# Identity and head mask made on chip, and the first weights loaded in two transfers

## The chip, the cores and the metric

The kernel runs on the 8 cores of one Trainium2 chip. Each core computes one sequence of the batch, with its own copy of all weights in its memory, and no core waits for another. The metric is the device time of the slowest core, in microseconds (us). All times below are in us from the start of a core's span unless marked ns.

## The reference, cut to what matters

Eight residual blocks follow one another on a sequence of 128 rows by 128 columns: four attention blocks over a context, each followed by a feed-forward block, most of them a mixture of eight experts.

```
x = x + L0_attention(layernorm(x), ctx, ctx, in_proj_w, in_proj_b, out_w, out_b)
x = x + L0_experts(layernorm(x), ..., gens, ...)
x = x + L1_attention(layernorm(x), ctx, ctx, ...)
x = x + L1_experts(layernorm(x), ...)
x = x + L2_attention(layernorm(x), ctx, ...)
x = x + L2_quantised_ffn(layernorm(x), ...)
x = x + L3_linear_attention(layernorm(x), ctx, ...)
x = x + L3_experts(layernorm(x), ...)
```

The first attention has 16 heads of 8 columns: query = xn Wq + bq, keys = ctx Wk + bk, values = ctx Wv + bv, softmax over the keys, then an output projection. The first experts' result is rotated by the matrix exponentials of three generator matrices (gens), which depend on no activation.

## The kernel before

One program runs on each core; the order of each engine's work is written out by hand, and engines wait on named semaphores. SP (SyncE) issues all loads on one queue, in the order of lines 343 to 358: x, the context (transposed), the first weights (load_params(0): weights of query, keys and values of the first attention and their three biases), the constants without the causal masks, the generators, three bias rows, the second weights (load_params(1)), two more sets of weights, the first experts, the masks, the second experts, the last two sets of weights and the third experts. What load_params(n) brings is given by LOADS (line 41) and by the order of PARAM_COLS (line 32): the columns between two names of one wide array, for 128 rows.

The constants (line 31) hold a 128x128 identity, an index row 0 to 7 (iota8), a mask of 128x4 that tells which of the four heads of a group a column belongs to (mask4), a second indicator (ind16) and two causal masks. The identity is used to turn tiles on TensorE (turn_norm, line 1205), to add x to an accumulation and, in two copies made by VectorE at lines 801 and 802, for the maxima and the output weights. The head mask spreads the keys over four heads' columns: Km, written by VectorE in masked_keys (line 853) for the first attention and by GpSimd in in_group (line 408) later.

The start of the kernel, by engines:

- GpSimd fills ones, neghalf and other small tiles (lines 384 to 391), waits for the variance and raises it to the power -1/2 (deviation, line 375), then waits for the constants and the generators and starts the series for the matrix exponentials (lines 428 to 441).
- VectorE waits for x, takes its mean and variance, and writes the normalised row xn (line 749). In attention(0) it then waits for the constants (line 800), makes the two copies of the identity, and writes the masked keys.
- TensorE waits for ones, runs keep_clock(WARM), 12 matmuls of 128x128 on ones whose result no one reads, then in attention(0) multiplies keys and values (keys_values(0, 3), line 1197), waits for the constants, turns xn (line 1207), waits for ScalarE's copy of it, multiplies the query (line 1225), runs keep_clock(EARLY_FILL), 4 more such matmuls, and waits for the query's copy and the masked keys before the scores of four head groups (line 1240). In the profile an fp32 matmul is two instructions, so that 12 of them are 24. After the scores it multiplies the generators (product_half, line 1333), turns scores, and so on.
- ScalarE loads its table, copies the turned row, adds the bias to the query (line 569), and copies the values.

The experts (lines 1452 to 1553) hand their work on by three sets of semaphores, up_ps, h_ready and down_ps, one of each for each of the three expert layers.

Of the kernel before, what the change touches and what calls it, by code (L numbers as in the profile page):

```python
# [6 lines left out]
T, D = 128, 128  # L7
# [23 lines left out]
CONST_COLS = dict(ident=128, iota8=8, mask4=4, ind16=16, causal_q=128, causal_k=128)  # L31
PARAM_COLS = dict(
    l0_wq=128, l0_wk=128, l0_wv=128, l0_bq=1, l0_bk=1, l0_bv=1,
    l0_wo=128, ln_gamma=1, ln_beta=1, abel_w=128, l0_gate=8, l0_gate_b=8, l0_b2=128, gc_a=128, gc_m=128, gc_b=1,
# [6 lines left out]
LOADS = [("l0_wq", "l0_bv"), ("l0_wo", "gc_b"), ("l1_wq", "l1_gate"), ("l2_wq", "null_v"), ("l2_wg", "l2_wd"),  # L41
         ("l3_wq", "l3_b2")]
# [19 lines left out]
def build(nc, x_in, ctx_in, gens_in, consts_in, params_in, rows_in, moe0_in, moe1_in, moe2_in, out):  # L62
# [6 lines left out]
    with ctx:  # L69
# [41 lines left out]
        def row(name, lo=0, n=None):  # L111
# [3 lines left out]
        ident = const("ident")  # L115
# [155 lines left out]
        up_ps, h_ready, down_ps = [[sem(f"{n}{m}") for m in range(3)]  # L271
                                               for n in ("up_ps", "h_ready", "down_ps")]
# [50 lines left out]
        WARM, EARLY_FILL = 12, 4  # L323


        @block.sync
        def _(sp):
            def load_params(n):
                first, last = LOADS[n]
                lo, hi = PARAM_AT[first][0], sum(PARAM_AT[last])  # L330
                sp.dma_start(params[:, lo:hi], params_in[:, lo:hi]).then_inc(params_loaded[n], 16)

            def load_experts(m):
                for i in range(E // EXPERTS_PER_LOAD):
                    e = slice(EXPERTS_PER_LOAD * i, EXPERTS_PER_LOAD * (i + 1))
                    place, to = experts_of([moe0, moe1, moe2][m], m), e
                    if m == 2 and i >= E // EXPERTS_PER_LOAD // 2:

                        sp.wait_ge(down_ps[0], E)
# [26 lines left out]
        def _(pool):  # L366
# [18 lines left out]
            nc.gpsimd.memset(neghalf[:], -0.5).then_inc(neghalf_made, 1)  # L385
            nc.gpsimd.memset(magic[:], MAGIC).then_inc(ones_made, 1)
# [12 lines left out]
            def head_keys(K):  # L399

                pool.wait_ge(k_ready, K)
                pool.wait_ge(st_ps, GR * K)
                in_group(Km[:], kT[:, K]).then_inc(km_ready, 1)
                if K == 2:
                    pool.wait_ge(km_ready, 3)
                    in_group(Kmr[:], kT[:, K]).then_inc(km_ready, 1)

            def in_group(dst, src):

                return nc.gpsimd.tensor_tensor(dst.rearrange("p (s t) -> p s t", s=HG), src.unsqueeze(1).broadcast_to([D, HG, T]),  # L410
                                               const("mask4").unsqueeze(2).broadcast_to([D, HG, T]), ALU.mult)
# [16 lines left out]
            pool.wait_ge(consts_loaded, 16)  # L428
# [58 lines left out]
        def _(act):  # L487
# [10 lines left out]
            def keys_values(K, ps):  # L498
                act.wait_ge(kv_ps, K + 1)
# [12 lines left out]
            def attention(K):  # L512
# [87 lines left out]
            def experts(m):  # L600
# [15 lines left out]
                for e in range(E):  # L616
# [6 lines left out]
                    act.wait_ge(up_ps[m], e + 1)  # L623
                    if e >= RING:
                        act.wait_ge(down_ps[m], e - RING + 1)
                    if m == 1:
                        nc.scalar.activation(hg[:, e % RING], src[:, 0:256], ACT.Tanh, scale=0.5).then_inc(tanh_gate, 1)  # L627
                    else:
                        bias_at = sum(MOE_W[m][:2])
                        for c in range(CHUNKS[m]):  # L630
                            last = nc.scalar.activation(hs[:, e % RING, 128 * c:128 * (c + 1)], src[:, 128 * c:128 * (c + 1)],  # L631
                                                        ACT.Gelu, bias=expert(m, e)[:, bias_at + c:bias_at + c + 1])
                        last.then_inc(h_ready[m], 1)
# [70 lines left out]
        def _(dve):  # L704
# [14 lines left out]
            mask = const("mask4").unsqueeze(2).broadcast_to([128, HG, T])  # L719
# [209 lines left out]
            def experts(m):  # L929
# [24 lines left out]
                for t in range(E + (lag if m == 1 else 0)):  # L954
# [5 lines left out]
                    if e >= 0:  # L960

                        dve.wait_ge(down_ps[m], e + 1)
# [46 lines left out]
            def gated_first(t):  # L1009

                src = up_at(1, t)
                dve.wait_ge(tanh_gate, t + 1)
                if t >= RING:
                    dve.wait_ge(down_ps[1], t - RING + 1)
                gates[t] = signal(nc.vector.scalar_tensor_tensor(hg[:, t % RING], hg[:, t % RING], 1.0, src[:, 0:256], ALU.add,
                                                                 ALU.mult))

            def gated(t):
                dve.wait_ge(dchain, gates[t])
                nc.vector.tensor_tensor(hs[:, t % RING, 0:256], up_at(1, t)[:, 256:512], hg[:, t % RING], ALU.mult)\  # L1020
                    .then_inc(h_ready[1], 1)
# [29 lines left out]
            def gate_weights(m, first=None, second=None):  # L1051
# [11 lines left out]
                if m != 1:  # L1063
# [3 lines left out]
                    top = [s[:, 2:3], s[:, 3:4]]  # L1067
                for k in range(2):
# [111 lines left out]

            dve.wait_ge(x_loaded, 16)
# [12 lines left out]
        def _(pe):  # L1194
            mm = nc.tensor.matmul

            def keys_values(K, ps):
                wk, wv = par(f"l{K}_wk"), par(f"l{K}_wv")
                if K == 0:
                    pe.wait_ge(ctx_loaded, 16)  # L1200
                    pe.wait_ge(params_loaded[0], 16)
# [13 lines left out]
            def attention(K):  # L1215
                g = GR * K
                if K == 0:
                    keys_values(0, 3)
                    pe.wait_ge(consts_loaded, 16)
                turn_norm(2 * K)  # L1220
                if K:
                    keep_clock(1, 5)
                    scale_row(2 * K)
# [4 lines left out]
                if K == 0:  # L1228
                    keep_clock(EARLY_FILL)
# [98 lines left out]
                elif K == 0:  # L1328
# [11 lines left out]
                    pe.wait_ge(ident_made, 1)  # L1340
# [43 lines left out]
            def output_weights(K, ps, at):  # L1384
                pe.wait_ge(ident_made, 2)
# [66 lines left out]
            def experts(m):  # L1452
# [26 lines left out]
                def up(e):  # L1479
# [3 lines left out]
                    if e >= ring:  # L1483
                        pe.wait_ge(h_ready[m], e - ring + 1)
# [3 lines left out]
                    last.then_inc(up_ps[m], 1)  # L1488

                def down(e):  # L1490
# [7 lines left out]
                    pe.wait_ge(h_ready[m], e + 1)  # L1498
# [6 lines left out]
                    last.then_inc(down_ps[m], 1)  # L1505
# [114 lines left out]
            keep_clock(WARM)  # L1620
            attention(0)
# [120 lines left out]
```

## Time and profile before

| | |
|---|---|
| median of 3 runs (lowest to highest) | 127.77 us (127.54 to 127.99) |
| the profiled execution | 127.94 us |
| its span on the slowest core (core 1) | 125.9 us |
| spans of the eight cores | 124.8 to 125.9 us |
| TensorE busy | 116.3 us, 92% |
| VectorE, ScalarE, GpSimd busy | 57%, 48%, 20% |
| moved by DMA | 14.18 MB |

The span runs from the first to the last instruction of a core; the profiled time has 2.04 us around the longest span. A matmul counts as busy while it is in the pipeline, so 92% does not say that TensorE is at its peak. "The chain" is the work that ended last, followed back from the last instruction, at each step to what released it.

### The profile page before, as it was taken

Reading aid. Unit: us, or ns where it says so; the run is one execution under the profiler, and the core shown is the slowest. Engines: PE = TensorE matmul, PEld = TensorE weight load, DVE = VectorE, ACT = ScalarE, POOL = GpSimd, SP = SyncE. Lnnn points to the kernel's source line nnn. Section 1 sums busy time; section 2 is a strip of 40 time slices with the busy share of each in tenths; the row PEclk is TensorE's granted clock in tenths of the full one; section 3 lists DMA queues with packets and bytes.
Section 4 is the critical chain, followed back from the end, with each engine's and each line's share of the span. In section 5 each row is a group of like instructions: output and inputs, shape, how many; then the busy total and the mean of one; then the engine's idle time right before and its main releaser. Section 6 shows DMA issues by size and latency. Waiting matters only on the chain.

```text
span 125.9 us, 2849 instructions; the slowest of 8 cores (124.8 to 125.9 us)
## 1 busy us (share of the span) xinstructions
PE 116.3 (92%) x1087; PEld 102.5 (81%) x1087; DVE 71.8 (57%) x258; ACT 60.3 (48%) x179; POOL 25.7 (20%) x52
## 2 busy tenths in 40 slices
PE   6969997999999999999999989969989899999992
PEld 6856896899998789787799956757978877899991
DVE  0236447724566688553479884959864876341241
ACT  4021751576346899892057361640600344387550
POOL 3135953456002000100770004001000103000000
PEclk9999999999999999959999999999999999999999
DMA  2899999999999994000000000000000000000000
GB/s 44 137 285 298 318 293 309 356 278 308 351 330 317 303 337 172 10 5 0 0 5 0 3 0 3 5 0 0 5 0 0 0 0 0 5 0 3 0 0 23
DMA packets 3472, 14.18 MB, mean 113 GB/s; under 512 B 385, under 2 KB 1154, under 8 KB 2818
## 3 DMA queue, kind: packets, MB, share of 16 engines
q1 hardware_dynamic: 3458, 14.00, 35.1%
q8 instruction: 8, 0.13, 0.5%
q14 instruction: 6, 0.05, 0.2%
HBM read 13.93 MB, written 0.07 MB: 111 GB/s over the span
## 4 chain that ended last, share of the span: by engine, by line
PE 65%; DVE 16%; ACT 7%; issue 4%; DMA 4%; POOL 1%; SPq 1%; POOLq 0%; DVEq 0%
PE bank L1487 15%; PE bank L1504 11%; PE bank L1273 6%; ACT hs L534 5%; DMA params<-params_in 4%; PE bank L1414 4%; PE bank L1400 4%; PE bank L1248 3%; PE bank L1240 2%; DVE rinv L835 2%; PE bank L1212 1%; PE bank L1260 1%; PE bank L1324 1%; PE bank L1378 1%; PE bank L1207 1%
## 5 line engine op out<-in xcount | busy, mean ns | idle before, releaser
L1400 PE MATMUL bank<-ones 128*128 128x128 f32 x168 | 24.5, 295 | 1.0 <-POOL ones L384 1.0
L1400 PEld LDWEIGHTS bank<-ones 128*128 128x128 f32 x168 | 22.8, 211 | 1.1 <-POOL ones L384 1.0
L1487 PE MATMUL bank<-xnT,moe 128*128 128x128 f32 x160 | 21.8, 278 | 0.3 <-DVE xnT L745 0.3
L1487 PEld LDWEIGHTS bank<-xnT,moe 128*128 128x128 f32 x160 | 19.5, 192 | 0.7 <-DVE xnT L745 0.7
L631 ACT ACTIVATE hs<-bank,moe 128x128 f32<-128x128 f32 x48 | 13.9, 367 | 8.4 <-PE bank L1487 8.4
L1504 PE MATMUL bank<-moe,hs 128*128 128x128 f32 x120 | 16.6, 277 | 0.3 <-DVE hs L1020 0.3
L1504 PEld LDWEIGHTS bank<-moe,hs 128*128 128x128 f32 x120 | 14.8, 192 | 0.7 <-DVE acc L976 0.4
L378 POOL TENSOR_TENSOR rstd<-veps,neghalf 128x1 f32<-128x1 f32 x7 | 3.9, 554 | 43.1 <-DVE veps L732 43.1
L976 DVE SCALAR_TENSOR_TENSOR acc<-bank,wgt,acc 128x128 f32<-128x128 f32 x16 | 5.6, 349 | 10.2 <-PE bank L1504 10.1
L488 ACT ACTIVATE early<-bank 128x384 f32<-128x384 f32 (+1 forms) x9 | 4.2, 467 | 5.6 <-PE bank L1414 2.5
L1414 PE MATMUL bank<-early 128*128 128x128 f32 x48 | 6.7, 283 | 0.0
L1414 PEld LDWEIGHTS bank<-early 128*128 128x128 f32 x48 | 5.8, 191 | 1.0 <-issue 1.0
L488 ACT ACTIVATE xnT<-bank 128x128 f32<-128x128 f32 x3 | 0.8, 278 | 11.9 <-PE bank L1207 11.9
L1273 PE MATMUL bank<-Ex,Vz 128*32 128x128 f32 x96 | 6.3, 300 | 0.2 <-ACT Ex L580 0.2
L826 DVE TENSOR_REDUCE negmb<-bank 128x4 bf16<-128x512 f32 x8 | 5.0, 684 | 2.5 <-PE bank L1240 2.5
L835 DVE RECIPROCAL rinv<-bank 128x128 f32<-128x128 f32 x3 | 2.9, 958 | 5.8 <-PE bank L1273 5.8
L580 ACT ACTIVATE Ex<-bank 128x512 f32<-128x512 f32 x8 | 4.3, 597 | 3.3 <-PE bank L1260 3.3
L1273 PE MATMUL bank<-Ex,Oz 128*32 128x128 f32 x96 | 5.8, 294 | 0.0
L1248 PEld LDWEIGHTS bank<-qT,Km 32*128 32x128 f32 x96 | 5.0, 186 | 1.0 <-issue 0.7
L534 ACT ACTIVATE hs<-bank,negF 128x128 f32<-128x128 f32 x16 | 5.6, 402 | 0.4 <-DVE negF L876 0.4
L1248 PE MATMUL bank<-qT,Km 32*128 32x128 f32 x96 | 5.7, 279 | 0.0
L627 ACT ACTIVATE hg<-bank 128x256 f32<-128x256 f32 x8 | 3.1, 384 | 5.4 <-PE bank L1487 5.4
(312 smaller groups left out, 218.7 us busy)
## 6 DMA issues: line engine op xcount, KB each, us to landing
moe<-moe_in SPq DMA_DIRECT2D x4, 1028.0 KB, 21.6
moe<-moe_in SPq DMA_DIRECT2D x4, 768.0 KB, 22.4
moe<-moe_in SPq DMA_DIRECT2D x4, 514.0 KB, 13.0
params<-params_in SPq DMA_DIRECT2D x1, 1100.0 KB, 27.5
params<-params_in SPq DMA_DIRECT2D x1, 802.0 KB, 9.7
params<-params_in SPq DMA_DIRECT2D x1, 768.0 KB, 26.1
params<-params_in SPq DMA_DIRECT2D x1, 455.0 KB, 7.2
early<-gens_in SPq DMA_DIRECT2D x1, 384.0 KB, 5.7
```

The source lines that it names most:

```text
L488: copy = lambda dst, src: nc.scalar.activation(dst, src, ACT.Copy)
L534: last = nc.scalar.activation(Ein[:, T * h:T * (h + 1)], bank[S_BANKS[1][r]][:, T * (h % HG):T * (h % HG + 1)], ACT.Exp, bias=negF[:, h:h ...
L631: last = nc.scalar.activation(hs[:, e % RING, 128 * c:128 * (c + 1)], src[:, 128 * c:128 * (c + 1)], ACT.Gelu, bias=expert(m, e)[:, bias_a ...
L826: nc.vector.tensor_reduce(negmb[:, K // 2, HG * r:HG * (r + 1)], bank[S_BANKS[K][r]][:].rearrange("p (s t) -> p s t", s=HG), AX.X, ALU.max ...
L835: link(nc.vector.reciprocal(rinv[:], sums_at(K)))
L976: nc.vector.scalar_tensor_tensor(into, down_at(m, e), w, x[:] if e == 0 else before, ALU.mult, ALU.add).then_inc(acc_done[m], 1)
L1248: mm(bank[ST_BANKS[K][r]][:, cols], Km[rr, cols], qT[rr, K // 2], start=K < 2 and s == 0, stop=True, skip_group_check=True)
L1273: return mm(dst[tile], left, Ex[:, T * h:T * (h + 1)], start=first, stop=True, skip_group_check=True)
L1400: mm(bank[ps][:, 0:128], ones[:], ones[:], start=True, stop=True)
L1414: last = mm(bank[ps + a][:, 128 * k:128 * k + 128], left[:, 1 - a, k, :], right[:, a, k, :], start=True, stop=True)
L1487: last = mm(up_at(m, e)[:, cols], expert(m, e)[:, cols], xnT[:, n], start=True, stop=True)
L1504: last = mm(down_at(m, e), left, right, start=c == 0, stop=c == CHUNKS[m] - 1)
```

## The change

The identity leaves the constants. GpSimd makes it right after the first two fills, by a selection over the tile of ones that keeps the diagonal (affine_select). The head mask leaves them too: VectorE makes it before it waits for x, by a reduction over the identity. The waits for the constants ahead of the turning, of the two copies and of GpSimd's series become waits for ident_made, which is counted up four times (identity, mask, two copies). What is left of the constants ahead of the masks, 24 columns, is loaded behind the second weights, and VectorE waits for it where it first reads the index row.

The first weights become two transfers: query, keys and two biases (258 columns, 129 KB), and directly behind them, at the place of the constants, the weights of the values alone (128 columns, 64 KB). The bias of the values moves to the second weights.

TensorE's order at the start changes: warm-up of 9 matmuls, turning of the row, 3 filling matmuls, then the wait for the context and the first weights, keys, query, wait for the values' weights, values (into bank 6), 2 filling matmuls, scores. The values are copied from bank 6 before the generators' product writes there. The three sets of the experts' semaphores become one of each, counted on through the layers.

```diff
-CONST_COLS = dict(ident=128, iota8=8, mask4=4, ind16=16, causal_q=128, causal_k=128)
+CONST_COLS = dict(iota8=8, ind16=16, causal_q=128, causal_k=128)
 PARAM_COLS = dict(
-    l0_wq=128, l0_wk=128, l0_wv=128, l0_bq=1, l0_bk=1, l0_bv=1,
+    l0_wq=128, l0_wk=128, l0_bq=1, l0_bk=1, l0_wv=128,
+    l0_bv=1, l0_wo=128, ...
-LOADS = [("l0_wq", "l0_bv"), ("l0_wo", "gc_b"), ...
+LOADS = [("l0_wq", "l0_bk"), ("l0_bv", "gc_b"), ...
+         ("l3_wq", "l3_b2"), ("l0_wv", "l0_wv")]
+FIRST_VALUES = 6
...
-        WARM, EARLY_FILL = 12, 4
+        WARM, EARLY_FILL, LATER_FILL = 9, 3, 2
...
             sp.dma_start(ctxT[:], ctx_in).then_inc(ctx_loaded, 16)
             load_params(0)
-            sp.dma_start(consts[:, 0:masks], consts_in[:, 0:masks]).then_inc(consts_loaded, 16)
+            load_params(FIRST_VALUES)
             sp.dma_start(gen, gens_in).then_inc(gens_loaded, 16)
             sp.dma_start(rows[:], rows_in).then_inc(rows_loaded, 16)
             load_params(1)
+            sp.dma_start(consts[:, 0:masks], consts_in[:, 0:masks]).then_inc(consts_loaded, 16)
             load_params(2)
...
             nc.gpsimd.memset(neghalf[:], -0.5).then_inc(neghalf_made, 1)
+            pool.wait_ge(ones_made, 1)
+            nc.gpsimd.affine_select(ident, ones[:], pattern=[[-1, 128]], base=0, channel_multiplier=1,
+                                    compare_op=ALU.is_equal, fill=0.0).then_inc(ident_made, 1)
...
-            pool.wait_ge(consts_loaded, 16)
+            pool.wait_ge(ident_made, 1)
             pool.wait_ge(gens_loaded, 16)
...
-                        act.wait_ge(km_ready, 1)
-                        values_copied(0, 3)
+                        act.wait_ge(kv_ps, 2)
+                        copy(V[:, 0], bank[6][:, 0:128]).then_inc(v_ready, 1)
...
                 if K == 0:
-                    dve.wait_ge(consts_loaded, 16)
                     nc.vector.tensor_copy(identb[:], ident).then_inc(ident_made, 1)
...
+                    dve.wait_ge(ident_made, 4)
                     masked_keys()
...
+                dve.wait_ge(consts_loaded, 16)
                 for k in range(2):
                     last = nc.vector.tensor_scalar(eq[:, k], const("iota8"), ...
...
+            dve.wait_ge(ident_made, 1)
+            nc.vector.tensor_reduce(mask4[:], ident.rearrange("p (k s d) -> p s k d", k=GR, s=HG), AX.XY,
+                                    ALU.add).then_inc(ident_made, 1)
             dve.wait_ge(x_loaded, 16)
             attention(0)
...
             def attention(K):
                 g = GR * K
+                turn_norm(2 * K)
                 if K == 0:
-                    keys_values(0, 3)
-                    pe.wait_ge(consts_loaded, 16)
-                turn_norm(2 * K)
-                if K:
+                    keep_clock(EARLY_FILL)
+                    pe.wait_ge(ctx_loaded, 16)
+                    pe.wait_ge(params_loaded[0], 16)
+                    mm(bank[3][:, 0:128], par("l0_wk"), ctxT[:], start=True, stop=True).then_inc(kv_ps, 1)
+                else:
...
                 if K == 0:
-                    keep_clock(EARLY_FILL)
+                    pe.wait_ge(params_loaded[FIRST_VALUES], 16)
+                    mm(bank[6][:, 0:128], ctxT[:], par("l0_wv"), start=True, stop=True).then_inc(kv_ps, 1)
+                    keep_clock(LATER_FILL)
...
                     pe.wait_ge(gens_loaded, 16)
+                    pe.wait_ge(v_ready, 1)
                     product_half(gen, gen, 6, 0).then_inc(gen_ps, 1)
-                    pe.wait_ge(v_ready, 1)
...
-                    last.then_inc(up_ps[m], 1)
+                    last.then_inc(up_ps, 1)
...
             keep_clock(WARM)
+            pe.wait_ge(ident_made, 1)
             attention(0)
```

## Rows read from the trace of the kernel before

**Rows 1.** The page, the chain that ended last: shares of the span by engine.
```profile
PE 65%; DVE 16%; ACT 7%; issue 4%; DMA 4%; POOL 1%; SPq 1%; POOLq 0%; DVEq 0%
```

**Rows 2.** The chain in order of time, to 9.55: start us, us, what.
```profile
1.64 5.18 DMA params<-params_in
...
6.95 0.46 PE bank L1202 x2
7.41 0.22 PE bank L1203 x2
7.63 0.18 PE bank L1207
...
7.83 0.29 ACT xnT L488
...
8.16 0.49 PE bank L1225 x2
8.65 0.89 PE bank L1400 x8
```

**Rows 3.** Timeline of core 1: start us, us, engine, line, operation, count [idle before].
```profile
0.88 0.10 POOL L385 MEMSET neghalf<- 128x1 f32 x1
...
0.99 5.12 PE L1400 MATMUL bank<-ones 128*128 128x128 f32 x24 [0.99 <-POOL ones L384]
...
2.10 0.43 SPq L347 DMA_DIRECT2D consts<-consts_in  x1
...
2.82 0.29 DVE L724 BATCH_NORM_STATS2 bn<-x 128x6 f32<-128x128 f32 x1 [2.82 <-DMA x<-x_in]
...
4.26 0.35 DVE L749 TENSOR_SCALAR xn<-x,mv,rstd 128x128 f32<-128x128 f32 x1 [0.73 <-POOL rstd L378]
...
8.40 0.51 POOL L431 TENSOR_SCALAR early<-early 128x384 f32<-128x384 f32 x1 [4.18 <-DMA early<-gens_in]
...
8.69 0.37 ACT L569 ACTIVATE qT<-bank,params 128x128 f32<-128x128 f32 x1 [0.58 <-PE bank L1225]
...
9.48 1.14 PE L1240 MATMUL bank<-Km,qT 32*128 32x512 f32 x8
```

**Rows 4.** DMA issues of core 1: count, KB, us from issue to landing.
```profile
params<-params_in SPq DMA_DIRECT2D x1, 193.5 KB, 5.2
...
consts<-consts_in SPq DMA_DIRECT2D x1, 78.0 KB, 5.3
...
ctxT<-ctx_in SPq DMA_DIRECT2D x1, 64.0 KB, 3.2
```

**Rows 5.** The cores: span and mean granted clock.
```profile
core 0: 124.8 us, clock 1.000
core 1: 125.9 us, clock 0.986
...
core 7: 125.2 us, clock 0.986
```

**Rows 6.** Timeline of core 7 (core 0's line is the same): the first scores.
```profile
8.76 1.14 PE L1240 MATMUL bank<-Km,qT 32*128 32x512 f32 x8
```

**Rows 7.** Windows of core 0, then core 7: us, TensorE busy, PEclk, DMA share, GB/s.
```profile
53.00:56.00 3.00, 2.40 (x48) 1.00 0.02 5
...
53.00:56.00 3.00, 2.97 (x36) 0.50 0.02 5
```

**Rows 8.** Groups of GpSimd by shape, core 1: busy us, mean ns, idle before.
```profile
L378 POOL TENSOR_TENSOR rstd<-veps,neghalf 128x1 f32<-128x1 f32 x7 | 3.9, 554 | 43.1 <-DVE veps L732 43.1
...
L439 POOL TENSOR_TENSOR early<-early,consts 128x384 f32<-128x384 f32 x1 | 1.7, 1728 | 0.1
...
L397 POOL COPY Vz<-V 128x128 f32<-128x128 f32 x3 | 0.9, 289 | 0.1
```

**Rows 9.** Window of core 1: us, TensorE busy, PEclk, DMA share, GB/s.
```profile
4.50:6.00 1.50, 1.50 (x10) 1.00 0.76 169
```

**Rows 10.** Timeline of core 4: the masked keys.
```profile
7.75 0.75 DVE L856 SCALAR_TENSOR_TENSOR Km<-bank,params,consts 128x512 f32<-128x512 f32 x1 [0.30 <-PE bank L1203]
```

More of the change, by code:

```diff
@@ L28 @@
 Y2 = (857 - 58 * ROOT) / 630
-CONST_COLS = dict(ident=128, iota8=8, mask4=4, ind16=16, causal_q=128, causal_k=128)
+CONST_COLS = dict(iota8=8, ind16=16, causal_q=128, causal_k=128)
 PARAM_COLS = dict(
-    l0_wq=128, l0_wk=128, l0_wv=128, l0_bq=1, l0_bk=1, l0_bv=1,
-    l0_wo=128, ln_gamma=1, ln_beta=1, abel_w=128, l0_gate=8, l0_gate_b=8, l0_b2=128, gc_a=128, gc_m=128, gc_b=1,
+    l0_wq=128, l0_wk=128, l0_bq=1, l0_bk=1, l0_wv=128,
+    l0_bv=1, l0_wo=128, ln_gamma=1, ln_beta=1, abel_w=128, l0_gate=8, l0_gate_b=8, l0_b2=128, gc_a=128, gc_m=128, gc_b=1,
     l1_wq=128, l1_wk=128, l1_wv=128, l1_wo=128, l1_bq=1, l1_bk=1, l1_bv=1,
@@ L39 @@
     l3_wq=512, l3_wo=512, lnq_g=512, lnq_b=512, lno_g=4, lno_b=4, l3_gate=8, l3_gate_b=8, l3_b2=128)
-LOADS = [("l0_wq", "l0_bv"), ("l0_wo", "gc_b"), ("l1_wq", "l1_gate"), ("l2_wq", "null_v"), ("l2_wg", "l2_wd"),
-         ("l3_wq", "l3_b2")]
+LOADS = [("l0_wq", "l0_bk"), ("l0_bv", "gc_b"), ("l1_wq", "l1_gate"), ("l2_wq", "null_v"), ("l2_wg", "l2_wd"),
+         ("l3_wq", "l3_b2"), ("l0_wv", "l0_wv")]
+FIRST_VALUES = 6
 ROW_COLS = dict(l0_bo=128, l1_bo=128, abel_b=128)
@@ L113, in row @@
             return rows[:, at + lo:at + (width if n is None else lo + n)]
-        ident = const("ident")
+        ident = sb("ident", [128, 128])[:]
+        mask4 = sb("mask4", [128, HG])
         identb = sb("identb", [128, 128], bf16)
@@ L270, in build @@
         lg_ps, gap_ready, gap_done = sem("lg_ps"), sem("gap_ready"), sem("gap_done")
-        up_ps, h_ready, down_ps = [[sem(f"{n}{m}") for m in range(3)]
-                                               for n in ("up_ps", "h_ready", "down_ps")]
+        up_ps, h_ready, down_ps = [sem(n) for n in ("up_ps", "h_ready", "down_ps")]
         abel_ps, abel_ready, xres_ready, y_ready, yT_ps, yT_ready, r_ps, gz_ready, tanh_ready = [sem(n) for n in (
@@ L337, in load_experts @@
                     if m == 2 and i >= E // EXPERTS_PER_LOAD // 2:
-                        sp.wait_ge(down_ps[0], E)
+                        sp.wait_ge(down_ps, E)
                         place, to = experts_of(moe0, 2), slice(e.start - E // 2, e.stop - E // 2)
@@ L401, in head_keys @@
                 pool.wait_ge(k_ready, K)
+                pool.wait_ge(ident_made, 4)
                 pool.wait_ge(st_ps, GR * K)
@@ L410, in in_group @@
                 return nc.gpsimd.tensor_tensor(dst.rearrange("p (s t) -> p s t", s=HG), src.unsqueeze(1).broadcast_to([D, HG, T]),
-                                               const("mask4").unsqueeze(2).broadcast_to([D, HG, T]), ALU.mult)
+                                               mask4[:].unsqueeze(2).broadcast_to([D, HG, T]), ALU.mult)
             def linear_context():
@@ L498, in keys_values @@
             def keys_values(K, ps):
-                act.wait_ge(kv_ps, K + 1)
+                act.wait_ge(kv_ps, K + 2)
                 if K == 1:
@@ L622, in experts @@
                     src = up_at(m, e)
-                    act.wait_ge(up_ps[m], e + 1)
+                    act.wait_ge(up_ps, E * m + e + 1)
                     if e >= RING:
-                        act.wait_ge(down_ps[m], e - RING + 1)
+                        act.wait_ge(down_ps, E * m + e - RING + 1)
                     if m == 1:
@@ L632, in experts @@
                                                         ACT.Gelu, bias=expert(m, e)[:, bias_at + c:bias_at + c + 1])
-                        last.then_inc(h_ready[m], 1)
+                        last.then_inc(h_ready, 1)
                     if m == 0 and e == 0:
@@ L717, in signal @@
                 return steps[0]
-            mask = const("mask4").unsqueeze(2).broadcast_to([128, HG, T])
+            mask = mask4[:].unsqueeze(2).broadcast_to([128, HG, T])
             def layer_norm(n):
@@ L960, in experts @@
                     if e >= 0:
-                        dve.wait_ge(down_ps[m], e + 1)
+                        dve.wait_ge(down_ps, E * m + e + 1)
                         if e and not (m == 0 and e >= LATE):
@@ L1013, in gated_first @@
                 if t >= RING:
-                    dve.wait_ge(down_ps[1], t - RING + 1)
+                    dve.wait_ge(down_ps, E + t - RING + 1)
                 gates[t] = signal(nc.vector.scalar_tensor_tensor(hg[:, t % RING], hg[:, t % RING], 1.0, src[:, 0:256], ALU.add,
@@ L1020, in gated @@
                 nc.vector.tensor_tensor(hs[:, t % RING, 0:256], up_at(1, t)[:, 256:512], hg[:, t % RING], ALU.mult)\
-                    .then_inc(h_ready[1], 1)
+                    .then_inc(h_ready, 1)
             gates = {}
@@ L1198, in keys_values @@
                 wk, wv = par(f"l{K}_wk"), par(f"l{K}_wv")
-                if K == 0:
-                    pe.wait_ge(ctx_loaded, 16)
-                    pe.wait_ge(params_loaded[0], 16)
                 mm(bank[ps][:, 0:128], wk, ctxT[:], start=True, stop=True)
@@ L1339, in attention @@
                     last.then_inc(gen_ps, 1)
-                    pe.wait_ge(ident_made, 1)
                     less_maxima(0)
@@ L1384, in output_weights @@
             def output_weights(K, ps, at):
-                pe.wait_ge(ident_made, 2)
+                pe.wait_ge(ident_made, 4)
                 pe.wait_ge(params_loaded[K + 1], 16)
@@ L1483, in up @@
                     if e >= ring:
-                        pe.wait_ge(h_ready[m], e - ring + 1)
+                        pe.wait_ge(h_ready, E * m + e - ring + 1)
                     for c in range(w1 // 128):
@@ L1497, in down @@
                             pe.wait_ge(acc_done[m], e - ring + 1)
-                    pe.wait_ge(h_ready[m], e + 1)
+                    pe.wait_ge(h_ready, E * m + e + 1)
                     for c in range(CHUNKS[m]):
@@ L1504, in down @@
                         last = mm(down_at(m, e), left, right, start=c == 0, stop=c == CHUNKS[m] - 1)
-                    last.then_inc(down_ps[m], 1)
+                    last.then_inc(down_ps, 1)
                 def router_turned():
```

## The prediction

> **What bounds the kernel now.** I read the page first: in the chain that ended last DMA holds 4% [rows 1]. The next view, the chain in order of time, shows what that 4% is: one transfer, the first weights, 5.18 us from issue at 1.64 to landing at 6.82 [rows 2]. As 5.18 / 125.9 is 4.1%, no other transfer is waited for on the chain. The loads bind at the start, and nowhere else.
>
> The chain then shows what follows the landing: keys, values, the turning of the normalised row (which needs the identity), its copy by ScalarE, the query and eight filling matmuls [rows 2]; the scores begin at 9.48 [rows 3]. Before 6.95 TensorE only ran its warm-up, 24 matmuls from 0.99 to 6.11, although the normalised row was there at 4.26 + 0.35 = 4.61 [rows 3]. It could not be turned: the identity came with the constants, issued at 2.10 [rows 3] and landing 5.3 later, at 7.4 [rows 4]. The row was 2.8 us old by then. At the other end, the query's copy is done at 8.69 + 0.37 = 9.06 [rows 3], so 0.42 us of the filling lies on the path.
>
> Does a shift at the start reach the end? The cores answer it. Core 7 starts its scores at 8.76 [rows 6] and spans 125.2; core 1 starts them at 9.48 and spans 125.9 [rows 3, 5]: 0.72 later, 0.7 longer. Core 0 also starts at 8.76, its line reads as core 7's, but it spans 124.8 [rows 5]; in 53 to 56 it is granted clock 1.00, where core 7 has 0.50, the 1.2 GHz level [rows 7]. That loss of 0.4 us lies late and most likely hits the slowest core of either kernel, so I leave it in. Otherwise what is won before the scores is won at the end, one to one.
>
> **The change, part by part.** *Identity and mask.* One GpSimd selection over 128x128 follows the fills of ones and of the small tile, which end at 0.88 + 0.10 = 0.98 [rows 3]. No row shows this operation. The nearest, a 128x128 copy on that engine, takes 0.29, and the longest GpSimd row, over three times the elements and two inputs, 1.73 [rows 8]; the lower bound is the 128x1 fill, 0.10 [rows 3]. I take 0.55, nearer to the copy: ready at 1.53. The mask is a VectorE reduction over 128x128, taken as long as the statistics over that size, 0.29 [rows 3]: done at about 1.9. VectorE's next work waits for x until 2.82 [rows 3], so both cost nothing. With 1.73 the mask ends near 3.1 and the row is 0.3 late, still far ahead of the weights. They can't gain anything either, as the row waits for x.
>
> *What leaves the path.* Turning (0.18), copy (0.29) and their hand-overs [rows 2] now run from 4.83: the warm-up of 9 has 18 matmuls at 5.12 / 24 = 0.213, so it ends at 0.99 + 3.84, after the row's 4.61 [rows 3]. Three fills add 6 x 0.213 = 1.28 at most, and TensorE is free at about 6.3. VectorE's two copies of the identity move from behind the constants to behind the row; at 0.29 each they end near 5.2, and the masked keys no longer queue behind them.
>
> *First weights smaller.* 193.5 KB become 129; the 64 KB of the values' weights are a transfer of their own directly behind. When does the smaller one land? No gain is one bound (128 rows go through the queue as before): 6.82. The other is a straight line between ctx, 64 KB in 3.2 us, and the 193.5 KB in 5.2 us [rows 4]: 4.2 us for 129 KB, or 5.84. Between these I go by the pace: from 4.5 to 6.0 the engines moved 169 GB/s [rows 9], so 64.5 KB less are 0.39 us, landing at 6.43. That is a middle value, and both ends stay in the range. The Trainium skill (DMA: Bandwidth & Descriptors, Specifications) speaks for less: it gives a limit of about 358 GB/s for a core, by which an estimate is 0.18 us and the forecast 0.2 us higher. The trace stands at half of that in this stretch, so the row decides.
>
> *Path of the keys after the landing at L:* wake 0.13 (6.82 to 6.95), two matmuls 0.46 [rows 2]; hand-over to VectorE 0.12, an estimate (core 1's values end at 7.63 [rows 2], and core 4, with the same times on TensorE, starts its masked keys at 7.75, having waited for just that [rows 10]); masked keys 0.75 [rows 10]; hand-over 0.05. Scores at L + 1.51. *Path of the query:* L + 0.59, two matmuls 0.22, 0.05, copy 0.37 [rows 2, 3]: L + 1.23. *TensorE's own path:* the values' weights land D later; wake 0.13, two matmuls 0.22, and four fills at 0.89 / 8, 0.45 [rows 2]: L + D + 0.80. The transfer now in that place, the constants of 78 KB, landed 0.58 after the first weights (7.40 less 6.82); by that 64 KB take 0.48. Up to 0.71 is free, so the keys are last.
>
> Scores at 6.43 + 1.51 = 7.94 in place of 9.48: **1.54 us less.** Next late would be the generators. Their product follows 1.14 of scores [rows 3], at 9.08; they had landed before 8.40, when GpSimd began on them [rows 3], and 78 KB fewer now lie ahead of them. Even with L at 5.84 they are wanted only at 8.49. The new wait ahead of that product, for the copy of the values, is met: ScalarE makes it behind the query, by L + 1.55, under the scores, and what queues behind it there is the product's own copy.
>
> *Edits at nothing.* SP issues four transfers ahead of the generators, as before. The small constants behind the second weights add one issue, 0.43 or so [rows 3], to all later loads, which no one on the chain awaits (the 4%). Their index row is first read by the first experts' gate, whose logits come behind the whole first attention; without that cover it would cost a transfer's few us there. The bias of the values rides with the second weights and is used beside them. One count in place of three for the experts changes names, not events.
>
> *Sum.* The profiled execution took 127.94: span 125.9 [rows 5] and 2.04 around it. With 1.54 less, 126.40. It stood 0.17 over the median of 127.77, so on the median the forecast is 126.2.
>
> **The rivals.** *(a) The transfer can't be shortened.* It lands at 6.82 as now, since the rows are as many, and the values' weights at the constants' 7.40: TensorE's path gives 8.20, the keys' 8.33, a gain of 1.15 and 126.6. For it: the engines run at half pace just then, whatever the size.
>
> *(b) The selection is slow; the other side.* VectorE's statistics, and so the row, stand behind it. It is free up to 2.82 less 0.29, 0.05 and 0.98: 1.5 us. Past that the row slips one for one. From the row's end to the scores lie 0.05, turning 0.18, six fills 0.67, keys 0.22, then 0.12, 0.75 and 0.05, in all 2.04; the scores stand at 9.48 again when the row ends at 7.44, 2.83 later than now, at a selection of 4.3 us. Any longer is slower than before: 5.5 us give 127.77 + 1.2 = 129.0. Against it: no GpSimd row is over 1.73, and the seven powers on 128x1, the engine's first arithmetic among them, have a mean of 0.554 [rows 8], which a first use with microseconds of loading would have lifted. The Trainium skill (GPSIMD Engine Reference, Instruction dispatch) says that the first call of a freshly loaded kernel pays some 6 us; an estimate from that page is 129.5. No run here shows such a load, and whether this operation needs one is open.
>
> *(c) The clock.* The warm-up shrinks. Were TensorE at its 1.2 GHz level when the scores begin, dense work would run at 0.213 a matmul in place of 0.111 [rows 2, 3]; over a stretch as long as the one of rows 7, 3 us, half is lost, 1.5 us: about 127.7, no change. Against it: warm-up, turning and fills are 25 matmuls to 6.3 at most, as 24 to 6.11 now, and after the pause from 6.11 to 6.95 the values' two took 0.22, the fast pace [rows 2].
>
> **How the numbers follow.** Forecast, scores 1.2 to 2.1 us earlier: 0.66. (a): 0.18. (b), a selection of over 1.5 us: 0.08, most of it past the turning point. (c): 0.08. The forecast's low end, L at 5.84, gives scores at 7.35 and 125.6 on the median; were most of the 0.4 of rows 7 spared as well, 125.3. (a) with the values' weights 0.5 us later still ends at 127.1. The range is 125.3 to 127.1 and leaves out (b), (c) and the other tails. A measurement here can tell 0.3%, or 0.38 us. Faster, that is the forecast, (a) and what of (b) and (c) still gains: 0.88. Same: 0.05. Slower: 0.07.
>
> **What would show it.** The chain should still open with a transfer of params, landing 0 to 1 us earlier, then keys, masked keys, and scores at 7.3 to 8.4; the turning near 4.9 and no early wait for constants; a selection under 1.5 us that no one waits for; and from scores to end 116.4 as before (125.9 less 9.48). It is wrong if the scores move and the end doesn't, if TensorE waits for the values' weights or the generators ahead of all else, or if VectorE waits for the identity past x.

## The result, and the profile after

The changed kernel takes 126.29 us (median of 4 runs, 126.18 to 126.37), the kernel before 127.73 on the same chip (127.54 to 127.99): a ratio of 0.9894 [0.9856, 0.9932], 1.44 us less. The forecast was 126.2 in a range of 125.3 to 127.1. The profiled execution took 126.18, with a span of 124.4 on the slowest core. Some executions of the kernel before and of C, E and G took 138 to 141 us, with cores of one die at a mean granted clock down to 0.81; they are left out of every number here.

The page's chain that ended last, shares of the span by engine, after:

```profile
PE 70%; DVE 16%; ACT 7%; issue 4%; POOL 1%; POOLq 0%; DVEq 0%
```

DMA, 4% of the chain before [rows 1], is gone. The chain in order of time of core 0, the slowest (start us, us, what), tells what stands in its place:

```profile
0.81 0.21 POOL ones L386
...
1.06 4.21 PE bank L1410 x18
5.27 0.21 PE bank L1214
5.49 1.28 PE bank L1410 x6
6.77 0.43 PE bank L1229 x2
7.19 0.32 PE bank L1234 x2
7.51 0.22 PE bank L1239 x2
7.74 0.45 PE bank L1410 x4
...
8.23 1.14 PE bank L1251 x8
```

No step here is a transfer. From the tile of ones on, TensorE works without a pause: warm-up (18), turning (L1214), six early fills, keys, query, values, four later fills, scores (L1251) at 8.23. Turning and fills are at the slow pace, 0.213 us each (1.28 / 6), and so are the keys (0.43 / 2); only the values (0.22 / 2) are at the fast pace of [rows 2]. Another path ends at the same time: the masked keys, which VectorE writes, are done at 7.33 + 0.75 = 8.08 (timeline below). The first weights had landed a microsecond before the keys began. The transfers of core 0 (count, KB, us from issue to landing):

```profile
params<-params_in SPq DMA_DIRECT2D x1, 129.0 KB, 3.8
...
params<-params_in SPq DMA_DIRECT2D x1, 64.0 KB, 3.7
```

Issued at 1.71, they landed at 5.5; the keys began at 6.56. The timeline of core 0 has the new instructions on the other engines (start us, us, engine, line, operation, count, idle before):

```profile
1.08 0.29 POOL L389 TENSOR_SCALAR_AFFINE_SELECT ident<-ones 128x128 f32<-128x128 f32 x1
...
1.41 0.29 DVE L1189 TENSOR_REDUCE mask<-ident 128x4 f32<-128x128 f32 x1 [1.41 <-POOL ident L389]
...
2.74 0.29 DVE L730 BATCH_NORM_STATS2 bn<-x 128x6 f32<-128x128 f32 x1 [1.04 <-DMA x<-x_in]
...
7.33 0.75 DVE L862 SCALAR_TENSOR_TENSOR Km<-bank,params,mask 128x512 f32<-128x512 f32 x1 [2.52 <-PE bank L1229]
```

The selection takes 0.29 us, and VectorE is back at its wait for x a microsecond before x comes. Other cores are held by the landing. In core 5 (timeline, TensorE) keys and values each wait for their weights, 0.20 and 0.46 us:

```profile
5.98 0.46 PE L1229 MATMUL bank<-ctxT,params 128*128 128x128 f32 x2 [0.20 <-DMA params<-params_in]
...
7.13 0.49 PE L1239 MATMUL bank<-params,ctxT 128*128 128x128 f32 x2 [0.46 <-DMA params<-params_in]
...
8.00 1.14 PE L1251 MATMUL bank<-Km,qT 32*128 32x512 f32 x8
```

Over the eight cores the scores begin at 7.29 to 8.23. The slowest start moved from 9.48 [rows 3] to 8.23, 1.25 us; the slowest span from 125.9 [rows 5] to 124.4, 1.5 us. The rest lies late. Windows of core 0, whose mean granted clock is 0.986 (core 1, without a fall, has 1.000 and spans 124.1; the fields behind the window: its length, busy us of TensorE, its weight loads, VectorE, ScalarE, GpSimd, then the granted clock, DMA share, GB/s):

```profile
50.00:52.00 2.00, 2.00 (x13) 1.67 (x12) 0.95 (x4) 1.58 (x4) 0.61 (x1) 0.91 0.21 86
52.00:54.00 2.00, 2.00 (x13) 1.77 (x13) 1.06 (x2) 1.96 (x8) 0.00 (x0) 0.50 0.00 0
54.00:56.00 2.00, 2.00 (x58) 1.89 (x58) 0.83 (x2) 1.98 (x6) 0.00 (x0) 0.73 0.03 8
```

The late fall to a granted clock of 0.50 (the 1.2 GHz level) is there as before [rows 7], but this core lost less by it: scores to end take 116.2 (124.4 less 8.23), against 116.4 in core 1 before. Cores without a fall need 116.0 to 116.1 in both kernels, wherever their scores begin, so a shift at the start does reach the end one to one.

### The profile page after: what moved, and what is told of

Read it like the earlier page. It is cut to its first block, busy times and chain, and to the rows that moved or that the text cites. A ratio compares the mean times of both kernels' runs of the same rounds, so it can differ in the third digit from the quotient of the medians.

```text
span 124.4 us, 2848 instructions; the slowest of 8 cores (123.3 to 124.4 us)
## 1 busy us (share of the span) xinstructions
PE 115.9 (93%) x1083; PEld 102.6 (82%) x1083; DVE 72.1 (58%) x259; ACT 60.3 (48%) x179; POOL 26.0 (21%) x53
## 4 chain that ended last, share of the span: by engine, by line
PE 70%; DVE 16%; ACT 7%; issue 4%; POOL 1%; POOLq 0%; DVEq 0%
PE bank L1497 15%; PE bank L1514 11%; PE bank L1410 8%; PE bank L1284 5%; ACT hs L540 5%; PE bank L1424 4%; PE bank L1259 3%; PE bank L1251 2%; PE bank L1335 2%; DVE rinv L841 2%; PE bank L1219 1%; PE bank L1271 1%; PE bank L1388 1%; PE bank L1214 1%; PE bank L1397 1%
```

## The experiments

Each was timed beside the kernel before on one chip, and ratios are to that. In the first group (A, C, D and E) the kernel before took 127.17 us, in the second (the changed kernel again, B, G, H) 127.27, in the third (D twice more, J, K) 127.27. The changed kernel in the second group took 126.07, 0.9903 [0.9883, 0.9922], a gain of 1.20 us. Before it ran, 0.9919 within 0.002 was expected of it if the smaller first transfer gives nothing, and 0.989 if it gives the 0.39 us of the prediction; this interval holds both, so by itself it decides nothing, and B, timed beside it, has to.

**A. Identity and mask alone.** The kernel before, its order and loads kept; the identity and the mask are made on chip and waited for in place of the constants (which still bring a copy that nobody reads).

```diff
-        ident = const("ident")
+        ident = sb("ident", [128, 128])[:]
+        mask4 = sb("mask4", [128, HG])
...
+            nc.gpsimd.affine_select(ident, ones[:], ...).then_inc(ident_made, 1)
...
-                    pe.wait_ge(consts_loaded, 16)
+                    pe.wait_ge(ident_made, 1)
```

> Kernel before with the identity and the mask made on chip; loads and TensorE's order as before (keys, values, turning, query, 4 fills, scores), constants still loaded whole. Theory (order and loads decide, not the identity by itself): on the slowest core of before the turning came right behind the values at 7.63, with the constants there at 7.4, so its scores stay at about 9.4 and the time at 127.7, within 0.3 us; only cores whose first weights landed early gain. Rival (the identity's arrival is what held the start): scores about 1.2 us earlier on every core, 126.5.

Measured: 127.12 us, 0.9995 [0.9983, 1.0008], scores at 8.26 to 9.02 (the first weights took 4.7 us at most here, 5.2 in the profile of the kernel before). In the chain of core 7 (start us, us, what) the transfer, the turning (L1216), its copy and eight fills are all still in line:

```profile
1.71 4.30 DMA params<-params_in
...
6.83 0.12 PE bank L1216
...
6.97 0.29 ACT xnT L493
...
7.79 0.89 PE bank L1409 x8
```

So an identity that is there early is worth nothing while the turning stands behind the weights in TensorE's order.

**B and C. The order with the old loads.** B is the changed kernel with every load as before (but for one column, the bias of the values, which stays with the second weights); C only puts the values' weights back into the first transfer and leaves the constants late.

```diff
-LOADS = [("l0_wq", "l0_bk"), ("l0_bv", "gc_b"), ...
-         ("l3_wq", "l3_b2"), ("l0_wv", "l0_wv")]
-FIRST_VALUES = 6
+LOADS = [("l0_wq", "l0_wv"), ("l0_bv", "gc_b"), ...
+         ("l3_wq", "l3_b2")]
+FIRST_VALUES = 0
...
-            load_params(FIRST_VALUES)
```

> TensorE's new order and the identity made on chip, with all loads as before: one first transfer of 193 KB, behind it the whole constants (160 columns, the identity among them, read for the index row and the indicator alone). Theory (order alone): ratio 0.992, as with one transfer and late constants. Rival (moving the constants back lets first weights and generators land earlier, and that is worth something): a ratio nearer to 1, by 0.002 to 0.004.

> Changed kernel with the values' weights put back into the first transfer (193 KB again, no second one), all else as changed. Theory (the split is worth what the smaller transfer lands earlier): keys start at the landing of 193 KB, up to 6.8 to 7.1 on the late cores in place of 6.56, scores up to 8.5, time 126.6 to 126.8. Rival (TensorE's own warm-up and fills bind, the split is worth nothing): scores at 8.2, 126.3.

Measured: B 126.19, 0.9905 [0.9886, 0.9924], beside 126.07 and 0.9903 for the changed kernel; C 126.13, 0.9919 [0.9903, 0.9935]. The chain of core 1 of C opens like that of the changed kernel:

```profile
1.06 4.21 PE bank L1409 x18
...
5.48 1.28 PE bank L1409 x6
6.76 0.43 PE bank L1228 x2
```

The landing says the same. From issue to landing the first weights took, over the eight cores, 3.7 to 4.7 us with 193 KB (B, mean 4.1), and 3.6 to 4.7 us with 129 KB (changed kernel beside it, mean 4.1). The latest core of B, then that of the changed kernel (both core 0):

```profile
params<-params_in SPq DMA_DIRECT2D x1, 193.0 KB, 4.7
...
params<-params_in SPq DMA_DIRECT2D x1, 129.0 KB, 4.7
```

Over all profiles of this case 129 KB took 4.04 us on the mean (72 cores; K, which issues them earlier, left out) and 193 KB 4.14 in A, B and C (24 cores); the kernel before, with a mean of 4.50 and up to 5.2, is the latest of all. So the smaller transfer lands some 0.1 us earlier, if at all, and within the noise of the times, some 0.2 us, the order brings the whole gain. One part of it was not taken alone: the new order also has two fills in place of four behind the query, and in the kernel before 0.42 us of these fills lay on the path [rows 3]. How much of the gain fewer fills alone would bring, no run shows.

**G and H. The values behind the scores.** G moves the values' product behind the scores, into a bank of its own; H is G with two early fills in place of three.

```diff
-                    pe.wait_ge(params_loaded[FIRST_VALUES], 16)
-                    mm(bank[6][:, 0:128], ctxT[:], par("l0_wv"), ...).then_inc(kv_ps, 1)
                     keep_clock(LATER_FILL)
...
+                    pe.wait_ge(params_loaded[FIRST_VALUES], 16)
+                    mm(bank[7][:, 0:128], ctxT[:], par("l0_wv"), ...).then_inc(kv_ps, 1)
```

> Changed kernel with the product of the values moved behind the scores (into bank 7), so that the wait for their weights is not ahead of the scores; 2 fills stay there. Theory (the slowest cores, at the slow pace, are held by fills and keys): scores of the slowest core 8.1 in place of 8.23, time 0 to 0.15 us less than the changed kernel. Rival (the wait for the values' weights, landing up to 7.1, decides): 0.4 us less or more.

> As the kernel with the values behind the scores, with 2 early fills in place of 3. Theory: at the slow pace the fills end 0.43 earlier, so keys at 6.13 or at the landing, scores at 7.7 to 7.9, 0.3 to 0.4 us less than the changed kernel. Rival (the fills carry the clock): as without any early fill, times on two levels, some 0.3 us below the changed kernel in some executions and 0.8 us above it in others.

Measured: G 126.28 (126.1 to 126.6), 0.9921 [0.9895, 0.9947]; H 126.06 (125.87 to 126.79), 0.991 [0.9884, 0.9936]. No gain over the changed kernel, and both expectations missed: the scores begin by 8.23 in G and by 7.99 in H (there behind the landing), and the time did not follow. In the chain of core 3 of G (start us, us, what) the scores begin at 8.23 all the same, now behind the masked keys:

```profile
7.34 0.76 DVE Km L862
...
8.23 1.14 PE bank L1249 x8
9.37 0.42 PE bank L1342 x2
```

Ahead of the scores the values filled time in which the masked keys were awaited; behind them they stand on the chain with 0.42 us, and cores without a fall need 116.2 to 116.4 us from scores to end in G and H, not 116.0 to 116.1. Moving them traded a free place for a paid one.

**E. The identity late.** Two GpSimd fills of 128x2048 are held ahead of the identity.

```diff
+            for k in range(2):
+                nc.gpsimd.memset(Ex[:], 0.0).then_inc(held, 1)
+                pool.wait_ge(held, k + 1)
             nc.gpsimd.affine_select(ident, ones[:], ...).then_inc(ident_made, 1)
```

> Changed kernel with two fills of a 128x2048 tile on GpSimd ahead of the identity (about 1.9 us each by the pace of the 128x544 fill), as a slow selection would be. Theory (the row waits for the mask on VectorE, free up to x's landing): identity near 5.2, row ready near 7.3, turning behind it, scores at 9.3 to 10.1 in place of 8.23, time 127.4 to 128.2, about that of the kernel before. Rival (the identity has more room than that, as the transfers hold the scores anyway): under 126.8.

Measured: 129.77 us (128.89 to 129.86), 1.0196 [1.017, 1.0222], more than either theory said. The profiled execution is the shortest, 128.89. In it the identity is ready at 5.10 in place of 1.37, the row ends at 7.13 in place of 4.55, and TensorE, with nothing to do, pauses 2.0 us. What follows differs from core to core. Timelines of TensorE, core 4 and then core 0 (columns as above), and the windows of core 4 (length, TensorE busy, granted clock, DMA share, GB/s):

```profile
7.29 0.30 PE L1218 MATMUL bank<-ident,xn 128*128 128x128 f32 x1 [2.01 <-DVE identb L810]
...
8.09 0.39 PE L1233 MATMUL bank<-ctxT,params 128*128 128x128 f32 x2
...
9.83 2.09 PE L1255 MATMUL bank<-Km,qT 32*128 32x512 f32 x8
```

```profile
7.28 0.45 PE L1218 MATMUL bank<-ident,xn 128*128 128x128 f32 x1 [2.01 <-DVE identb L810]
...
8.80 0.63 PE L1233 MATMUL bank<-ctxT,params 128*128 128x128 f32 x2
...
10.70 1.14 PE L1255 MATMUL bank<-Km,qT 32*128 32x512 f32 x8
```

```profile
6.00:8.00 2.00, 0.71 (x7) 1.00 1.03 261
8.00:10.00 2.00, 2.00 (x17) 0.67 0.93 267
10.00:12.00 2.00, 2.00 (x9) 0.50 0.93 289
```

Core 4 comes out of the pause at the fast pace, then falls to the granted clock 0.50, where its scores take 2.09 us instead of 1.14. Core 0 comes out at the slow pace, keeps it through turning, fills and products, and begins the scores 0.87 later. In both the scores end near 11.9, against 9.37 in the slowest core of the changed kernel. A late identity costs twice: the row is late, and behind the pause TensorE runs slowly for a stretch in six of the eight cores, three of them at the slow pace and three at a granted 0.50 (cores 1 and 2 begin their scores at 9.51, at the fast pace). The three executions at 129.77 and above have cores of 128.0 to 128.1 us at a mean granted clock of 1.000; none of them has a profile, so what makes their last 0.9 us is open.

**D. No early fills,** 12 executions, and later two more, each with a profile.

```diff
-        WARM, EARLY_FILL, LATER_FILL = 9, 3, 2
+        WARM, EARLY_FILL, LATER_FILL = 9, 0, 2
```

> Changed kernel without the 3 filling matmuls behind the turning. Theory (on cores still at the slow pace the six fill instructions end at 6.56, after the first weights have landed, and hold the keys): keys at the landing, 5.6 to 6.2, scores at 8.0 at the latest, where the values' weights (landing up to 7.1) hold them; 126.0, 0.2 to 0.3 us less than the changed kernel. Rival 1 (the transfer binds): no change, 126.3. Rival 2 (the fills bring the clock up): more of the first attention at the 1.2 GHz pace, 126.8 to 127.8.

> The kernel with no early fills, once more with a profile. It was timed on two levels, 125.4 to 126.1 us and 127.0 to 127.5 us, and only the lower one has been seen in a profile (scores begin at 6.9 to 7.8 us in every core). If the clock makes the upper level, a profile at 127.0 us or more has a core whose granted clock is 0.50 for about 3 us between 6 and 14 us and whose first scores take about 2.1 us instead of 1.14; a profile at 126.1 us or less has no such core. If something else makes it (a late transfer, the generators), the upper level comes without that fall.

> The same kernel a second time, since each execution has about an even chance of the upper level: above 127.0 us with a core at a granted clock of 0.50 between 6 and 14 us if the clock makes the level, below 126.1 us with none.

Measured: the first time 12 executions in two groups, six at 125.44 to 126.07 us and six at 126.97 to 127.50 (a mixture that no single ratio describes). The two later ones took 127.13 and 127.54, so both are of the upper group. Timeline of TensorE in core 0, the slowest, of the second (127.54), then core 5 of the same execution:

```profile
6.51 0.76 PE L1229 MATMUL bank<-ctxT,params 128*128 128x128 f32 x2 [1.03 <-DMA params<-params_in]
7.07 0.64 PE L1234 MATMUL bank<-xnT,params 128*128 128x128 f32 x2
7.50 0.63 PE L1239 MATMUL bank<-params,ctxT 128*128 128x128 f32 x2
7.92 1.06 PE L1410 MATMUL bank<-ones 128*128 128x128 f32 x4
8.91 1.96 PE L1251 MATMUL bank<-Km,qT 32*128 32x512 f32 x8
```

```profile
6.10 0.46 PE L1229 MATMUL bank<-ctxT,params 128*128 128x128 f32 x2 [0.93 <-DMA params<-params_in]
...
7.60 1.14 PE L1251 MATMUL bank<-Km,qT 32*128 32x512 f32 x8
```

In core 0 everything from the keys to the scores runs at half the pace: 1.96 us for the scores, and for query, values and fills 0.64, 0.63 and 1.06 instead of 0.39, 0.39 and 0.61. Its scores end at 10.87; core 5, landing 0.4 earlier, is done with them at 8.74. Core 0 spans 125.8, core 5 123.7. In the first execution, cores 5 and 7 are the slow ones (scores of 1.69 and 1.86, spans 125.4 and 125.2); the other six cores span 123.3 to 124.3. That the pace of TensorE makes the upper group holds. The form in which it was expected fell: the granted clock reads 1.00 in all of it, as this window of core 0 shows (fields as in the windows of core 0 above):

```profile
6.50:10.80 4.30, 4.29 (x18) 2.71 (x18) 0.75 (x1) 0.65 (x2) 2.31 (x4) 1.00 1.00 278
```

The same is true of warm-ups: in core 0 of the changed kernel the stretch from 1.1 to 5.0 us holds 18 matmuls in 3.90 us with 1.00 beside it. This is a clock not yet risen, as in core 0 of E, not one that fell. The pause alone does not decide it: core 0 of the first execution waited 1.21 us for its weights and came out fast (keys 0.46). Which cores it hits is open.

**J and K. Two early fills.** J is the changed kernel with two early fills in place of three, four matmuls in the trace in place of six. K issues the first weights ahead of the context as well.

```diff
-        WARM, EARLY_FILL, LATER_FILL = 9, 3, 2
+        WARM, EARLY_FILL, LATER_FILL = 9, 2, 2
...
+            load_params(0)
             sp.dma_start(ctxT[:], ctx_in).then_inc(ctx_loaded, 16)
-            load_params(0)
```

> The changed kernel with two early fills at each place in place of three. Theory (the fills at the slow pace hold the first products at 6.56 us): the six fills of 1.28 us become four, 0.43 us less, so keys begin at 6.1 to 6.4 us where the first weights have landed by then, the scores of the slowest core at 7.8 to 8.1 us, and the time is 0.1 to 0.3 us under the changed kernel's 126.1 to 126.3. Rival: TensorE is then too idle, and the time falls on two levels as without fills, 125.5 to 126.1 and 127.0 to 127.5 us.

> The kernel with two early fills, and the first weights issued ahead of the context rows on SyncE. Theory (with fewer fills the landing of the first weights is what ends last): they land up to 0.45 us earlier in the late cores, scores at 7.8 us or before, 0.2 to 0.4 us under the changed kernel, 125.7 to 126.1 us. Rival: the context rows land as much later and the turning takes the place of the weights, 126.0 to 126.3 us.

Measured: J 126.13 (126.02 to 126.19), 0.9911 [0.9897, 0.9925]; K 125.97 (125.48 to 126.01), 0.9891 [0.9872, 0.9911]. Neither falls into two groups as D did. In J the start moved as expected, keys at 5.70 to 6.44 and the slowest scores at 7.94, but the time did not. Its slowest core is number 3, whose scores stand at 7.71; its chain opens with the landing (4.37 us from 1.71, keys at 6.21), and its windows show why it is last all the same (length, TensorE busy, granted clock, DMA share, GB/s):

```profile
50.00:52.00 2.00, 2.00 (x15) 0.97 0.00 0
52.00:54.00 2.00, 1.69 (x17) 0.50 0.00 0
54.00:56.00 2.00, 2.00 (x57) 0.67 0.03 8
```

From scores to end core 3 takes 116.6 us (124.3 less 7.71), core 0, without the fall, 116.1 (124.0 less 7.94). In this execution the late fall took back 0.5 us, more than the 0.29 won at the start; in another, of 126.19, the slowest core shows no fall, so the fall does not explain all five. In K the five executions part by it: 125.48 and 125.50 with a mean granted clock of 1.000 in all eight cores, and 125.97, 125.98 and 126.01 with 0.986 in two. The chain of the 125.48, in core 1 (span 123.7), opens so:

```profile
1.06 4.21 PE bank L1410 x18
5.27 0.21 PE bank L1214
5.49 0.85 PE bank L1410 x4
6.34 0.31 PE bank L1229 x2
...
6.78 0.76 DVE Km L862
...
7.68 1.14 PE bank L1251 x8
```

K has the lowest median here: 0.10 us under the changed kernel's in the second group, on the same chip, with overlapping intervals. Where no core falls it is 125.5, against 126.23, 125.90 and 126.02 for the three such executions of the changed kernel. What makes the clock fall in some cores and not in others is open. The rival of K is there in part: in cores 2, 3 and 6 the keys wait 0.20 to 0.55 us for the context, now the later of the two. The order of the issues by itself was not tried with three fills, so how much of this is the weights' place stays open.

## Why the prediction was right, and where its sum was not

- **The order.** The turning, its copy and half of the fills behind the query left the path, as forecast, and this alone was priced at 1.15 us with the landing unmoved (rival (a), 126.6). B, which has the order and none of the new loads, gains 1.08 of the 1.20 us that the change gains beside it, a difference within the noise, and A, with the identity alone, gains nothing. The step is shown; how it divides between turning and fills is not.
- **First weights smaller, 0.39 us.** This is the term that was mis-sized: the landing moved by some 0.1 us on the mean (4.04 against 4.14), and the time by nothing that can be told. The pace of the queue, 169 GB/s [rows 9], was turned into time per KB. The landing 5.2 us behind the issue that the term starts from is also the latest of any profile; 193 KB took 3.6 to 4.7 in A, B and C. Rival (a) was right that the transfer is not much shortened. By the limit that the Trainium skill gives (DMA: Bandwidth & Descriptors, Specifications), 358 GB/s, the estimate was 0.18 us; that is nearer, and the runs can't tell it from nothing.
- **TensorE's own path.** The prediction let TensorE end 0.23 us ahead of the keys (1.51 less 0.48 and 0.80), but its path began at the values: with keys and query ahead of them it is 0.13 + 0.46 + 0.22 + 0.22 + 0.45 = 1.48, no shorter than the keys' path. The time up to the keys was mis-sized too. TensorE was to be free by about 6.3, and its fills ended at 6.56. The warm-up started at 1.06 in place of 0.99, and its 18 matmuls took 4.01 to the turning in place of 3.84: 5.12 / 24 was the mean of one core, and in the eight cores before the 24 took 4.76 to 5.49. So the keys began at 6.56, which is what the forecast has (6.43 and 0.13), but by luck: fills held them, not the landing at 5.5. The 0.29 us lie behind them, 1.67 to the scores in place of 1.38: 0.77 from the start of the keys to the masked keys in place of 0.58, as the keys were at the slow pace, and 0.15 from the masked keys to the scores in place of 0.05. That hand-over is 0.13 in the chain of G above as well (8.10 to 8.23), where TensorE waited for just that. Landing and fills nearly tie: in the changed kernel's second profile the chain of its slowest core opens with a transfer of params again, 4.68 us from 1.71.
- **The sum came out** partly by luck. From profile to profile the time fell by 1.76 us (127.94 to 126.18) in place of 1.54. The start gave 1.25, the late fall of the clock cost the slowest core 0.25 less than before, and what lies around the span took 1.78 in place of 2.04, which no edit was to move. The medians fell by 1.44, and in the second group by 1.20, nearer to the 1.15 of rival (a) than to the forecast. The forecast left the late loss in, as its size could not be told: in K 0.5 us goes with it, in the changed kernel less (126.03 to 126.37 with a fall in some core, 125.90 to 126.23 without).
- **Selection and mask.** 0.29 us against 0.55 taken, hidden either way. That the first call of a freshly loaded GpSimd kernel pays some 6 us, as the Trainium skill has it (GPSIMD Engine Reference, Instruction dispatch), does not show here, in a row or in a gap: the selection, the first of its kind, starts 0.03 us behind the fill ahead of it, takes 0.29, and VectorE reads its result at 1.41.
- **Rival (b), a slow selection.** The mechanism holds in E: a row that ends 2.5 us later than before (7.13, not 4.61) gives 128.89 in the profiled execution and 129.77 on the median. Its price was too low. The scores were to follow 2.04 us behind the row's end, at 9.17 and so still earlier than before; in E they follow 2.4 (core 1) to 3.6 us (core 0) behind it, the most where TensorE is at the slow pace.
- **Rival (c), the clock at the scores.** It did not come in the changed kernel, though the margin was smaller than argued: the keys of the slowest core were still slow. In D it comes in 8 of 14 executions by their times (two of the eight have a profile), at about 127.2 us, where 127.7 had been worked out.
- **What was to show it.** Scores at 7.3 to 8.4: 7.29 to 8.23. Turning near 4.9: 5.07 in core 0. No early wait for the constants, and a selection that nobody waits for: so. That the chain would still open with a transfer of params failed in the profiled execution. 116.4 us from scores to end: 116.2.

## What to carry to other kernels

Making a tile early is worth nothing by itself; what paid here was what the early tile allows, moving independent work ahead of a wait in an engine's order. When the wait for a transfer shrinks, ask what the engine itself does until then: filling work that was free under a long wait becomes the bound, yet taking all of it out can lose more through the clock than the wait was worth, so try the amounts between. Where the slowest of several cores sets the time, a gain at the start shows only as far as a later loss does not fall on the same core; compare executions with and without it before calling an edit worthless.

## What the runs showed of the hardware

- The time from issue to landing of the first weights, issued 1.64 to 1.72 us into the span on all eight cores, hardly followed their size: 129 KB took 3.5 to 4.8 us, mean 4.04, and 193 KB 3.6 to 4.7, mean 4.14, in A, B and C, and 3.9 to 5.2 in the kernel before. The generators' 384 KB took 4.7 in core 0 of the changed kernel.
- A granted clock of 1.00 does not say that TensorE runs at its fast pace. In the warm-up and in the upper group of D it reads 1.00 while each of the two instructions of an fp32 matmul of 128 columns takes 0.213 us; after the rise it takes 0.11. Such a stretch is seen in the durations alone: scores of 1.96 us there, 2.09 at the granted 0.50 in E, 1.14 at the fast pace.
- Filling matmuls behind the turning, which look like waste, keep TensorE from staying at its slow pace in some core. Without them 8 of 14 executions lost 1.0 to 1.5 us. With three (six in the trace) none of the 22 of the changed kernel, B and C did by their times, with two none of the ten of J and K, and at most one of H's six (126.79).
